# Six attention units a round in the chunk rounds, chunk norms ahead of the key maxima, and softmax divisions spread over attention

## The chip, the cores and the metric

The kernel runs on 8 cores of one Trainium2 chip, each core on its own quarter of the query rows of one of two sequences. The time is device microseconds of the slowest core. The kernel before has a median of 1086.83 us over 3 runs (1086.26 to 1086.93).

## What is computed

One transformer layer on x of 2 x 4096 x 2048, cut to what matters:

```
cq  = layernorm(x @ w_dq)                    # 128 wide
q   = cq @ w_uq ; the last 32 of each head's 128 get rope         # 16 heads
ckv, kr = split(x @ w_dkv)                   # 128 + 64 wide
ckv = layernorm(ckv) ; kr = rope(kr)         # the keys' 64 rope columns, shared by 4 kv heads
k_nope, v = split(ckv @ w_ukv)
attn = softmax(causal(q k^T / sqrt(128))) v  # 16 query heads on 4 kv heads
x = layernorm(x + attn @ w_o)
x = layernorm(x + ffn(x))                    # two 2048 x 4096 matmuls on quantised values, relu squared
```

The exponentials of the softmax are taken against a bound on each query tile's scores (root of largest |q|^2 + |k|^2 norms) and not against the true row maximum. The bound is the same for a whole tile row, so its constant drops out in the division by the row sum.

## The kernel before, in words

**Chunk rounds.** Keys, values and queries are made in eight rounds r of 512 rows. A round's x comes as four pieces of 1024 KB over SP's queue into a ring of five slots; POOL casts each to bf16 (xT, six buffers, L465), and PE multiplies it with w_dkv and w_dq (`main`, L528, matmuls L549 and L554) into PSUM. `main(r, k, part)` is piece k of the round, split in "head" and "rest"; in piece 0 the rest must wait until DVE has normalised the tiles of round r-1 out of the same banks (zA, L1115). DVE does the layer norms and key rope (`norm`, L1068), ACT the reciprocal roots (`rstd`, L1481). PE transposes the results (`turn`, L560), DVE copies them (`turned`, L1121: zT, cqT, the keys' rope rows kr), PE makes the keys' other half (`knope`, L577) and ACT copies it (`keys`, L1498). The queries of round r-2 are made in round r: `uq_rope` (L585), `qrope` on DVE (L1133), `uq_nope` (L593) and `uq_turn` (L602) in two halves, each copied out of banks 5 and 6 by ACT (`qcopy`, L1488) before the next half may start.

**Bounds.** Keys are squared on ACT (`ksquare`, L1505), queries on ACT for rounds 0 and 1 (`qsquare`, L1492) and on POOL later (L453, two halves). PE sums them (`norms`, L612), DVE takes the maximum (`kqred`, L1148) and turns it into a bound (`bound_of`, `bound_rows`, `bound_spread`, L1153 to L1173) with a root and an exponential on ACT (`root`, `bound_exp`, L1515, L1520) and a broadcast on PE (`bound`, L636) between. Four such bounds cover query tiles 0, 1, 2 to 4 and 5 to 7.

**Attention.** There are 32 groups n (8 query tiles of 4 kv heads), each a row of units: a unit is the scores of one or two key tiles (`scores`, L645), their exponential on ACT (`exps`, L1527, matched line L1534), and the product with the latents z (`values`, L682). Units of groups 0 to 9 hold one tile of 512 columns (62 of them, `SINGLE` is 62); later ones hold two (252). Up to unit 40 (`LONE`) all scores use one PSUM bank, so `scores(k)` waits for the exponential of unit k-1; then two. PE's order is written out by hand: `step()` (L737) issues the next scores and the values of the unit before. In rounds 4 to 7 there are 9, 10, 10 and 10 steps. After the rounds, the last queries and the last keys are made between 23 more single units, then a loop runs over the double ones. When a group's last unit is done DVE copies its accumulator (`unnormed`, L1179).

**Beside the double units** three things run by unit number: `UNIT_AT` places 64 products of w_uv and w_o on PE (`unit`, L701, copied by DVE, L1203), `SUM_AT` 48 sums of FFN weights on DVE (`wsums`, L1205, 2.28 us each, units 64 to 301), and `SUMS` the divisions. A division is `sums` on PE (L717, matmul L725), `weigh` on DVE (L1183: reciprocal and a diagonal, L1192), two units later `spread` on PE (L729, matmul L731) and `normed` on DVE (L1196). Each division's first matmul waits for the division before it (`BEFORE`). Before, groups 0 to 9 are divided from unit 70 on, between the due ones, one every third unit: 18 divisions stand before unit 128 and 13 behind it inside attention.

Output projection, layer norm, quantisation and FFN follow.

Of the kernel before, what the change touches and what calls it, by code (L numbers as in the profile page):

```python
# [69 lines left out]
LONE, SINGLE = 40, 62  # L70


def attention_pairs():
    pairs = []
    for n in range(4 * OWN):
        i = n // 4
        if n < 10:
# [7 lines left out]
        for r, (tiles, diag) in enumerate(runs):  # L85
            k = len(pairs)
            at0 = k % 2 * 1024 if k >= SINGLE else 512 if k > LONE and k % 2 else 1536
            pairs.append(Pair(n, tiles, diag, r == 0, r == len(runs) - 1, at0))
# [5 lines left out]
assert LAST_OF[7] == LONE - 1 and LAST_OF[9] == SINGLE - 1  # L94
# [59 lines left out]
def _write(c):  # L154
# [28 lines left out]
    with top:  # L183
# [138 lines left out]
        BOUND_BANK = (7, 7, 7, 6)  # L322
        BOUND_IN = {4: 0, 5: 1, 8: 2}
# [18 lines left out]
        def slot_bank(n):  # L342
            return 4 if n < 10 else 4 + n % 2
# [46 lines left out]
        with nc.Block() as blk:  # L390
# [55 lines left out]
            def _(p):  # L446
# [14 lines left out]
                for n in range(32):  # L461
# [8 lines left out]
                    if r_ >= 5 and k_ < 2:  # L470
                        qsquare(r_ - 3, k_)
# [54 lines left out]
            def _(e):  # L526
# [33 lines left out]
                def turn(r):  # L560
# [4 lines left out]
                    else:  # L565
                        e.wait_ge(consts, NCONST)
                    for j in range(4):
# [17 lines left out]
                def uq_rope(r):  # L585
                    e.wait_ge(dve1, c("dve1", "cqT", r))
                    e.wait_ge(dve1, c("dve1", "kqred", r - 1) if r else c("dve1", "kr", 0))
                    if r + 2 in BOUND_IN:
                        e.wait_ge(act1, c("act1", "bexp", BOUND_IN[r + 2]))
# [3 lines left out]
                def uq_nope(r, half):  # L593
                    if half:
                        e.wait_ge(act1, c("act1", "qc", r, 0))
# [16 lines left out]
                def norms(j):  # L612
# [3 lines left out]
                    elif j == 7:  # L616
                        e.wait_ge(dve1, c("dve1", "qrope", 7))
                    else:
# [63 lines left out]
                def values(k):  # L682
                    p_ = PAIRS[k]
                    e.wait_ge(act2, c("act2", "exp", k))
                    if p_.first and p_.n >= 12:
                        e.wait_ge(dve2, c("dve2", "o", p_.n - 2))
                    elif p_.first and p_.n == 11:
# [58 lines left out]
                for r in range(NCH):  # L746
                    early = r >= 4
                    main(r, 0, "head")
                    if r >= 5:
                        step()  # L750
                    main(r, 0, "rest")
                    if r in BOUND_IN:
                        bound(BOUND_IN[r])
                    if early:
                        step()
# [30 lines left out]
                    if early:  # L786
                        step()
# [5 lines left out]
                assert lead[0] == LONE - 1  # L793
                step()
                bound(2)
# [3 lines left out]
                step()  # L799
# [20 lines left out]
                uq_turn(7, 0)  # L820
                step()
# [10 lines left out]
                for k in range(SINGLE - 2, NP_ + 5):  # L832
# [4 lines left out]
                    if k == 66:  # L837
                        norms(8)
                    elif k == 72:
                        bound(3)  # L840
# [12 lines left out]
                def out(t, k):  # L853
# [6 lines left out]
                    if k == 0 and t == 2:  # L860
                        e.wait_ge(dve2, c("dve2", "ot", 9))
# [171 lines left out]
            def _(v):  # L1033
# [34 lines left out]
                def norm(r, free=None):  # L1068

                    lo, hi = sorted(pair_of(r))  # L1070
                    b = BOUND_IN.get(r + 1)
# [40 lines left out]
                    for k in turn_order:  # L1112
# [98 lines left out]
                norm_frees = {4: 2, 5: 4}  # L1211
                later = {4: ((), (0,), (1,)), 5: ((3,), (), ()), 6: ((), (), (5,)), 7: ((), (6,), ())}
                for r in range(1, NCH):
                    norm(r - 1, norm_frees.get(r - 1))
                    if r == 1:
                        wuq_scaled()
                    after_norm, after_rope, after_turn = later.get(r, ((), (), ()))
                    for n in after_norm:
                        unnormed(n)
# [8 lines left out]
                unnormed(7)  # L1228
                qrope(6)
                turned(7)  # L1230
                kqred(6)
                qrope(7)
                unnormed(8)
                kqred(7)
                o_at = {LAST_OF[n] + 1: n for n in range(9, 32)}
                for k in range(SINGLE - 2, len(PAIRS) + 5):
                    if k == 67:
                        kqred(8)
                        bound_of(3)
                    elif k == 70:  # L1240
                        bound_rows(3)
                    elif k == 74:
# [221 lines left out]
            def _(a):  # L1464
# [80 lines left out]
                for r in range(NCH):  # L1545
                    early = r >= 4
                    if r >= 5:
                        step()
                    if r in BOUND_IN:
# [224 lines left out]
```

## Time and profile before

| | |
|---|---|
| median of 3 runs | 1086.83 us |
| the profiled execution | 1084.3 us |
| its span, slowest core (core 6) | 1082.8 us |
| the eight cores' spans | 1074.1 to 1082.8 us |
| PE busy | 973.4 us (90%) |
| DVE busy | 676.7 us (62%) |
| ACT busy | 473.2 us (44%) |
| POOL busy | 277.0 us (26%) |

The profile is one execution on the slowest core, times from the span's start. Rounds 0 to 7 run to 162.9 us, attention to about 505 us, the rest is projection and FFN. A row's idle time in square brackets is the time that its engine stood before it, with what ended it. A slice of the page is a fortieth of the span, 27.1 us. In tables of stretches the columns are the stretch, its length, busy us of each engine with the number of its instructions, PE's granted clock as a share of 2.4 GHz, DMA share and GB/s.

### The profile page before, as it was taken

To read this page: it belongs to the slowest core of one execution; us is meant where nothing else is said; L and a number is where in the kernel's file an instruction comes from. 1 tells how busy PE (TensorE), PEld (TensorE's weight loads), DVE (VectorE), ACT (ScalarE), POOL (GpSimd) and SP (SyncE) were. 2 spreads that over 40 slices of the span, in tenths; PEclk is the share of its full clock that TensorE was granted. 3 is DMA by queue.
4 is the path that set the end of the run, shared out by engine and by line. 5 is a ranking of instruction groups with operands and counts; after the bars stand their busy time and mean duration, and the time that the engine had idled before them with its cause. 6 is when DMAs were issued, how large, how long until landed. Compare 5 with 4: busy or idle time off the path is not lost.

```text
span 1082.8 us, 17067 instructions; the slowest of 8 cores (1074.1 to 1082.8 us)
## 1 busy us (share of the span) xinstructions
PE 973.4 (90%) x5356; PEld 475.5 (44%) x5356; DVE 676.7 (62%) x1000; ACT 473.2 (44%) x563; POOL 277.0 (26%) x156
## 2 busy tenths in 40 slices
PE   2677787777898999999999999999999999999996
PEld 1565563333333333333444544444444444444443
DVE  1366545477876677673788875555556898452444
ACT  1056566866898999997245111111111452000001
POOL 2454443411121222210011022222224203522200
PEclk9699897999999999999999999999999999999999
DMA  8997570365699799885958753444446804743133
GB/s 271 341 340 251 187 244 20 126 224 200 231 347 315 268 315 316 303 277 213 348 218 305 271 189 114 146 147 150 151 156 221 292 33 155 281 152 145 45 155 156
DMA packets 34499, 233.34 MB, mean 216 GB/s; under 512 B 3952, under 2 KB 4976, under 8 KB 6768
## 3 DMA queue, kind: packets, MB, share of 16 engines
q1 hardware_dynamic: 31536, 220.72, 57.7%
q10 hardware_dynamic: 2736, 10.49, 2.7%
q8 instruction: 49, 0.80, 0.3%
q0 software_dynamic: 144, 1.05, 0.2%
q14 instruction: 34, 0.28, 0.1%
HBM read 219.66 MB, written 12.58 MB: 214 GB/s over the span
## 4 chain that ended last, share of the span: by engine, by line
PE 77%; DVE 9%; issue 5%; DMA 4%; ACT 4%; POOL 0%; SPq 0%; DVEq 0%; ACTq 0%; POOLq 0%
PE ps L917 19%; PE ps L1004 15%; PE ps L674 10%; PE ps L863 10%; PE ps L696 9%; DMA ring<-x_pc 4%; PE ps L974 4%; PE ps L549 3%; PE ps L712 2%; ACT e L1534 2%; DVE dg L1192 1%; DVE hTi L1382 1%; DVE wsum L1208 1%; PE ps L608 1%; PE ps L731 1%
## 5 line engine op out<-in xcount | busy, mean ns | idle before, releaser
L1534 ACT ACTIVATE e<-ps,negB 128x1024 bf16<-128x1024 f32 (+3 forms) x314 | 295.2, 976 | 62.6 <-PE ps L674 39.3
L511 POOL TENSOR_SCALAR wq<-ring 128x2048 bf16<-128x2048 int32 x64 | 126.9, 1993 | 409.9 <-DVE ring L1277 189.8
L917 PE MATMUL ps<-xqA,wq 128*128 128x512 bf16 x1024 | 222.0, 379 | 1.0 <-ACT xqA L1618 1.0
L674 PE MATMUL ps<-q,kf 128*128 128x512 bf16 (+1 forms) x576 | 171.8, 367 | 26.6 <-ACT e L1534 24.8
L696 PE MATMUL ps<-e,zt 128*128 128x512 bf16 (+1 forms) x576 | 169.3, 368 | 1.3 <-ACT e L1534 0.6
L1004 PE MATMUL ps<-wq,hT 128*128 128x512 bf16 x768 | 165.9, 379 | 0.0
L917 PEld LDWEIGHTS ps<-xqA,wq 128*128 128x128 bf16 x1024 | 100.1, 98 | 121.2 <-issue 1.5
L500 POOL CAST wob<-ring 128x2048 bf16<-128x2048 f32 x32 | 61.2, 1921 | 218.5 <-PE ps L712 113.2
L1649 ACT ACTIVATE rl<-ps 128x512 f32<-128x512 f32 x64 | 38.2, 597 | 179.4 <-PE ps L917 163.6
L1004 PEld LDWEIGHTS ps<-wq,hT 128*128 128x128 bf16 x768 | 75.1, 98 | 90.6
L863 PE MATMUL ps<-wp,q 128*128 128x512 bf16 x512 | 112.3, 379 | 0.0
L1208 DVE TENSOR_REDUCE wsum<-ring 128x1 f32<-128x2048 f32 x48 | 109.2, 2275 | 0.0
L549 PE MATMUL ps<-wdkvb,xT 128*128 128x192 bf16 x512 | 67.0, 275 | 45.4 <-POOL xT L465 29.4
L674 PEld LDWEIGHTS ps<-q,kf 128*128 128x128 bf16 x576 | 50.2, 98 | 113.9 <-issue 88.9
L1347 DVE TENSOR_TENSOR hmx<-ps,hmx 128x512 f32<-128x512 f32 x62 | 42.8, 690 | 84.6 <-ACT rl L1649 84.5
L696 PEld LDWEIGHTS ps<-e,zt 128*128 128x128 bf16 x576 | 52.8, 98 | 52.2 <-issue 4.9
L863 PEld LDWEIGHTS ps<-wp,q 128*128 128x128 bf16 x512 | 49.7, 98 | 58.3
L1685 ACT ACTIVATE mv<-mv 128x1 f32<-128x1 f32 x8 | 1.6, 203 | 168.5 <-DVE mv L1452 168.5
L465 POOL CAST xT<-ring 128x2048 bf16<-128x2048 f32 x32 | 60.4, 1893 | 52.7 <-DMA ring<-x_pc 51.5
L549 PEld LDWEIGHTS ps<-wdkvb,xT 128*128 128x128 bf16 x512 | 47.4, 109 | 52.4 <-issue 49.0
L1391 DVE SCALAR_TENSOR_TENSOR y<-ps,srow,y 128x512 f32<-128x512 f32 x32 | 23.9, 748 | 67.1 <-PE ps L1004 62.1
L1203 DVE CAST wp<-ps 128x512 bf16<-128x512 f32 x64 | 43.8, 684 | 26.4 <-PE ps L712 26.4
(150 smaller groups left out, 1011.6 us busy)
## 6 DMA issues: line engine op xcount, KB each, us to landing
ring<-w_pc SPq DMA_DIRECT2D x128, 1024.0 KB, 7.0
ring<-x_pc SPq DMA_DIRECT2D x32, 1024.0 KB, 14.1
ring<-wo_pc SPq DMA_DIRECT2D x32, 1024.0 KB, 9.3
out_own<-y SPq DMA_DIRECT2D x7, 1024.0 KB, 3.9
y<-x_own SPq DMA_DIRECT2D x5, 1024.0 KB, 9.2
y<-x_dram ACTq DMA_DIRECT2D x4, 1024.0 KB, 8.6
x_dram<-yt ACTq DMA_DIRECT2D x3, 1024.0 KB, 4.4
yt<-x_own SPq DMA_DIRECT2D x2, 1024.0 KB, 23.7
```

The lines of the kernel that those rows point to most:

```text
L465: p.tensor_copy(xT[n % 6][:], ring[SLOT[("x", n)]][:]).then_inc(pool1, 1)
L500: p.tensor_copy(wob[n % 4][:], ring[SLOT[("wo", n)]][:]).then_inc(pool2, 1)
L511: p.tensor_scalar(wq[n % 8][:], ringi[SLOT[("wf", n)]][:], 1.0, -1.0, op0=ALU.min, op1=ALU.max).then_inc(pool4_, 1)
L549: i = e.matmul(ps[:, o_:o_ + 192], xT[n % 6][:, q_ * 512 + j * P:q_ * 512 + (j + 1) * P], wdkvb[:, dc * 192:(dc + 1) * 192], start=dc == 0 ...
L674: i = e.matmul(ps[:, at0 + o_:at0 + o_ + w], Kf[:, ko:ko + P], rhs, start=True, stop=not p_.diag)
L696: i = e.matmul(dst, zt[:, kt * P:(kt + 1) * P], E[k % 3][:, o_:o_ + w], start=p_.first and a == 0, stop=p_.last and a == len(p_.tiles) - 1)
L863: i = e.matmul(bank(k), Q4[t][:, h * P:(h + 1) * P], Wp[h][:, k * 512:(k + 1) * 512], start=h == 0, stop=h == H - 1)
L917: i = e.matmul(bank(bnk), wq[n % 8][:, k % 4 * 512 + b * P:k % 4 * 512 + (b + 1) * P], ap3(xqA, half * 4 * D + k * P, [[OWN * D, P], [D, 4 ...
L1004: i = e.matmul(bank(DOWN_BANK[oc][q]), hT[:, kb * 1024 + q * P:kb * 1024 + (q + 1) * P], wq[n % 8][:, k % 4 * 512:(k % 4 + 1) * 512], star ...
L1203: done2(v.tensor_copy(Wp[u // 4][:, u % 4 * 512:(u % 4 + 1) * 512], bank(6)), "wp", u)
L1208: done2(v.tensor_reduce(wsum[:, k:k + 1], ring[SLOT[item]][:], axis=AX.X, op=ALU.add, apply_absolute_value=True), "ws", k)
L1534: a.activation(E[k % 3][:, 0:p_.width], ps[:, p_.at0:p_.at0 + p_.width], AF.Exp, scale=CSC, bias=negB[:, p_.n:p_.n + 1]).then_inc(act2, 1)
```

## The change

- Early units are 6 in each of rounds 4 to 7 (24, `LONE` is 24), in place of 39; 27 single units follow between the rounds' end and the first double one. Groups of single units are 0 to 8 (51 units); group 9 is now of double units (6 for 11). 309 units in place of 314.
- On DVE, a round's norm writes z and cqb first; kqred, the bound's operations and the copies of finished groups stand behind. The third bound's spread moves behind the last `qcopy`.
- The first half of Q's copy goes from ACT to DVE, behind qrope. Both key squares of a round stand together at the start of ACT's round.
- POOL's query squares: both halves behind the fourth cast of a round, in place of one behind each of the first two.
- The bounds' broadcasts are placed elsewhere in PE's order (the first behind uq_nope, the second behind uq_turn, the third among the last queries); the first one uses bank 4.
- Divisions: group n above 8 two units behind its last; groups 0 to 8 one by one, each halfway between two later groups' ends.
- Products, weight sums and the fourth bound move 8 to 11 unit numbers forward, as the double units start earlier.

```diff
-LONE, SINGLE = 40, 62
+LONE, SINGLE = 24, 51
...
-        if n < 10:
+        if n < 9:
...
-UNIT_AT = {76 + 37 * u // 10: u for u in range(64)}
+UNIT_AT = {68 + 37 * u // 10: u for u in range(64)}
...
-    _at = 62 + 51 * _k // 10
+    _at = 52 + 51 * _k // 10
...
 def sums_order():
-    left, due, at, k = list(range(10)), list(range(10, 32)), {}, 70
-    while left or due:
-        if due and LAST_OF[due[0]] + 2 <= k:
-            at[due.pop(0)] = k
-            k += 3
-        elif left:
-            at[left.pop(0)] = k
-            k += 3
-        else:
-            k += 1
+    at = {n: LAST_OF[n] + 2 for n in range(9, 32)}
+    for n in range(9):
+        at[n] = (LAST_OF[2 * n + 12] + LAST_OF[2 * n + 13]) // 2 + 2
     return at
...
-        BOUND_BANK = (7, 7, 7, 6)
-        BOUND_IN = {4: 0, 5: 1, 8: 2}
+        BOUND_BANK = (4, 7, 7, 6)
+        BOUND_AFTER = {3: 0, 4: 1, 7: 2}
...
-                    if r_ >= 5 and k_ < 2:
-                        qsquare(r_ - 3, k_)
+                    if r_ >= 5 and k_ == 3:
+                        qsquare(r_ - 3, 0)
+                        qsquare(r_ - 3, 1)
...
                     main(r, 0, "head")
-                    if r >= 5:
-                        step()
                     main(r, 0, "rest")
-                    if r in BOUND_IN:
-                        bound(BOUND_IN[r])
-                    if early:
-                        step()
                     if r >= 2:
                         uq_rope(r - 2)
                         uq_nope(r - 2, 0)
-                    main(r, 1, "head")
+                    if r == 4:
+                        bound(0)
                     if early:
                         step()
+                    main(r, 1, "head")
                     main(r, 1, "rest")
...
                         uq_turn(r - 2, 0)
-                    if early:
-                        step()
+                    if r == 5:
+                        bound(1)
+                        main(r, 3, "head")
                     if r >= 1:
                         turn(r - 1)
-                    main(r, 3, "head")
+                    if r != 5:
+                        main(r, 3, "head")
...
                         norms(r - 2)
-                    if early:
-                        step()
                     if r >= 1:
                         knope(r - 1)
...
-                    if r >= 2:
-                        kqred(r - 2)
-                    if b is not None:
-                        bound_of(b)
                     rk = rkt[r % 2]
...
-                    if b is not None:
-                        bound_rows(b)
-                    if free is not None:
-                        unnormed(free)
                     v.wait_ge(act1, c("act1", "rstd", r))
...
+                    if r >= 2:
+                        kqred(r - 2)
                     if b is not None:
+                        bound_of(b)
+                    for n in free:
+                        unnormed(n)
+                    if b is not None:
+                        bound_rows(b)
+                    if b == 0:
                         bound_spread(b)
+
+                def qcopy(r):
+                    v.wait_ge(pe1, c("pe1", "q", r, 0))
+                    done1(v.tensor_copy(Q4[r][:, 0:1024], ps[:, 5 * 512:7 * 512]), "qc", r, 0)
...
-                later = {4: ((), (0,), (1,)), 5: ((3,), (), ()), 6: ((), (), (5,)), 7: ((), (6,), ())}
+                later = {4: ((), (), (0,)), 5: ((1,), (), (2,)), 6: ((3,), (), ()), 7: ((), (4,), ())}
...
+                    if r >= 2:
+                        qcopy(r - 2)
+                    if r == 5:
+                        bound_spread(1)
                     turned(r - 1)
...
-                def qcopy(r, half):
-                    a.wait_ge(pe1, c("pe1", "q", r, half))
-                    done1(a.activation(Q4[r][:, 1024 * half:1024 * half + 1024], ps[:, 5 * 512:7 * 512], AF.Copy), "qc", r, half)
+                def qcopy(r):
+                    a.wait_ge(pe1, c("pe1", "q", r, 1))
+                    done1(a.activation(Q4[r][:, 1024:2048], ps[:, 5 * 512:7 * 512], AF.Copy), "qc", r, 1)
```

## Rows read from the trace of the kernel before

**Rows 1.** The page's slices: PE, busy tenths in 40 slices of 27.1 us.

```profile
PE   2677787777898999999999999999999999999996
```

**Rows 2.** Stretches behind the rounds: length, busy us by engine, clock, DMA.

```profile
162.90:201.40 38.50, 28.29 (x188) 14.33 (x186) 17.46 (x49) 29.22 (x43) 15.21 (x10) 0.82 0.05 15
201.40:301.00 99.60, 80.85 (x444) 35.08 (x444) 78.09 (x97) 69.98 (x73) 19.31 (x11) 0.97 0.62 225
301.00:494.70 193.70, 181.36 (x900) 74.41 (x899) 137.12 (x134) 175.45 (x172) 42.04 (x22) 1.00 0.88 308
```

**Rows 3.** Stretches of rounds 2 to 7, norm and main pieces in turn.

```profile
67.32:72.89 5.57, 2.85 (x37) 2.07 (x35) 5.09 (x22) 3.76 (x6) 2.98 (x2) 1.00 1.01 343
72.89:80.23 7.34, 7.34 (x95) 6.79 (x96) 3.93 (x9) 4.64 (x4) 4.66 (x4) 1.00 0.99 336
80.23:87.21 6.98, 3.06 (x40) 2.12 (x39) 6.18 (x26) 3.76 (x6) 3.85 (x3) 1.00 1.00 336
87.21:99.90 12.69, 11.97 (x118) 10.03 (x119) 5.84 (x11) 8.48 (x11) 3.79 (x2) 0.87 0.99 319
99.90:111.53 11.63, 5.24 (x57) 3.18 (x55) 9.12 (x34) 6.12 (x10) 9.14 (x6) 0.91 0.35 135
111.53:125.28 13.75, 12.74 (x120) 10.36 (x120) 5.07 (x11) 6.61 (x10) 1.99 (x2) 0.83 0.77 240
125.28:133.55 8.27, 5.29 (x50) 2.86 (x48) 5.53 (x23) 6.08 (x11) 5.79 (x4) 1.00 0.11 18
133.55:143.70 10.15, 10.10 (x111) 8.24 (x112) 3.96 (x9) 6.63 (x9) 5.34 (x4) 1.00 0.85 267
143.70:151.24 7.54, 5.31 (x55) 3.22 (x53) 5.66 (x23) 4.08 (x8) 5.01 (x3) 1.00 0.57 211
151.24:162.88 11.64, 10.46 (x112) 8.37 (x112) 5.05 (x10) 8.41 (x12) 4.39 (x5) 1.00 0.69 266
```

**Rows 4.** Timeline of PE, the start of round 5's main piece.

```profile
111.53 0.32 PE L549 MATMUL ps<-wdkvb,xT 128*128 128x192 bf16 x1 [4.24 <-DVE cqb L1115]
```

**Rows 5.** Timeline of DVE in the norm piece ahead of round 5.

```profile
101.71 0.69 DVE L1181 CAST q<-ps 128x512 bf16<-128x512 f32 x1 [1.75 <-PE ps L696]
102.32 1.08 DVE L1075 BATCH_NORM_STATS2 bsA<-ps 128x6 f32<-128x128 f32 x5
...
103.93 0.66 DVE L1150 TENSOR_REDUCE kq<-ps 128x1 f32<-128x512 f32 x1
...
108.48 1.34 DVE L1166 TENSOR_TENSOR ex<-rt,constf 128x4 f32<-128x4 f32 x1
```

**Rows 6.** Groups by shape, 87.2 to 202 us: count, busy us, mean ns, idle before.

```profile
L1534 ACT ACTIVATE e<-ps,negB 128x512 bf16<-128x512 f32 x42 | 28.2, 687 | 10.9 <-PE ps L674 7.4 <-PE ps L677 3.1
...
L1490 ACT ACTIVATE q<-ps 128x1024 bf16<-128x1024 f32 x12 | 12.3, 1025 | 12.0 <-PE ps L608 12.0
```

**Rows 7.** Timeline of DVE: the 1st, 14th and last of 48 weight sums.

```profile
203.48 2.28 DVE L1208 TENSOR_REDUCE wsum<-ring 128x1 f32<-128x2048 f32 x1
...
299.43 2.28 DVE L1208 TENSOR_REDUCE wsum<-ring 128x1 f32<-128x2048 f32 x1
...
494.69 2.28 DVE L1208 TENSOR_REDUCE wsum<-ring 128x1 f32<-128x2048 f32 x1
```

**Rows 8.** Waits (us, times, longest) from 201.4 to 301, then 301 to 494.7.

```profile
PEld ps L725 <- issue: 14.8, 18, 2.1
PEld ps L731 <- issue: 8.2, 6, 3.2
...
PEld ps L725 <- issue: 7.2, 13, 1.9
PEld ps L731 <- issue: 4.0, 6, 1.1
```

**Rows 9.** Timeline of all engines: a division's diagonal beside a POOL cast.

```profile
215.63 1.90 POOL L500 CAST wob<-ring 128x2048 bf16<-128x2048 f32 x1 [3.89 <-DMA ring<-wo_pc]
...
215.82 2.25 DVE L1192 TENSOR_TENSOR dg<-constb,rec 128x512 bf16<-128x512 bf16 x1
```

More of the change, by code:

```diff
@@ L86, in attention_pairs @@
             k = len(pairs)
-            at0 = k % 2 * 1024 if k >= SINGLE else 512 if k > LONE and k % 2 else 1536
+            at0 = (k - SINGLE) % 2 * 1024 if k >= SINGLE else 512 if k > LONE and k % 2 else 1536
             pairs.append(Pair(n, tiles, diag, r == 0, r == len(runs) - 1, at0))
@@ L342, in slot_bank @@
         def slot_bank(n):
-            return 4 if n < 10 else 4 + n % 2
+            return 4 if n < 9 else 4 + n % 2
         def slot(n, b=None):
@@ L684, in values @@
                     e.wait_ge(act2, c("act2", "exp", k))
-                    if p_.first and p_.n >= 12:
+                    if p_.first and p_.n >= 10:
                         e.wait_ge(dve2, c("dve2", "o", p_.n - 2))
-                    elif p_.first and p_.n == 11:
+                    elif p_.first and p_.n == 9:
                         e.wait_ge(act1, c("act1", "qc", 7, 1))
@@ L791, in _ @@
                         step()
-                assert lead[0] == LONE - 1
+                assert lead[0] == LONE
                 step()
-                bound(2)
                 step()
@@ L798, in _ @@
                 uq_nope(6, 0)
-                step()
                 step()
@@ L820, in _ @@
                 uq_turn(7, 0)
+                bound(2)
                 step()
@@ L1066, in rope_table, with norm @@
                     return ap3(rk, at0 + 64 * s_, [[256, P], [64, m], [32, 2], [1, 32]])
-                def norm(r, free=None):
+                def norm(r, free=()):
                     lo, hi = sorted(pair_of(r))
-                    b = BOUND_IN.get(r + 1)
+                    b = BOUND_AFTER.get(r)
                     spots = [tile_at(r, j) for j in range(4)] + [own_at(r)]
@@ L1209, in wsums @@
                                           apply_absolute_value=True), "ws", k)
-                norm_frees = {4: 2, 5: 4}
-                later = {4: ((), (0,), (1,)), 5: ((3,), (), ()), 6: ((), (), (5,)), 7: ((), (6,), ())}
+                later = {4: ((), (), (0,)), 5: ((1,), (), (2,)), 6: ((3,), (), ()), 7: ((), (4,), ())}
                 for r in range(1, NCH):
-                    norm(r - 1, norm_frees.get(r - 1))
+                    after_norm, after_rope, after_turn = later.get(r, ((), (), ()))
+                    norm(r - 1, after_norm)
                     if r == 1:
                         wuq_scaled()
-                    after_norm, after_rope, after_turn = later.get(r, ((), (), ()))
-                    for n in after_norm:
-                        unnormed(n)
                     if r >= 2:
@@ L1227, in _ @@
                 norm(7)
-                unnormed(7)
                 qrope(6)
+                unnormed(5)
+                qcopy(6)
                 turned(7)
                 kqred(6)
+                unnormed(6)
                 qrope(7)
-                unnormed(8)
+                qcopy(7)
+                bound_spread(2)
+                unnormed(7)
                 kqred(7)
-                o_at = {LAST_OF[n] + 1: n for n in range(9, 32)}
+                o_at = {LAST_OF[n] + 1: n for n in range(8, 32)}
                 for k in range(SINGLE - 2, len(PAIRS) + 5):
-                    if k == 67:
+                    if k == 56:
                         kqred(8)
                         bound_of(3)
-                    elif k == 70:
+                    elif k == 59:
                         bound_rows(3)
-                    elif k == 74:
+                    elif k == 65:
                         bound_spread(3)
@@ L1546, in _ @@
                     early = r >= 4
[L1547 to L1550 removed]
                     if r >= 2:
                         ksquare(r - 2, 0)
+                        ksquare(r - 2, 1)
+                    if r - 1 in BOUND_AFTER:
+                        root(BOUND_AFTER[r - 1])
+                    if r == 4:
+                        bound_exp(0)
                     if early:
                         step()
[L1555 to L1556 removed]
                     if 1 <= r < NCH - 1:
@@ L1561, in _ @@
                     if early:
-                        step(3)
-                    if r >= 2:
-                        qcopy(r - 2, 0)
-                    if early:
-                        step(2)
-                    if r >= 2:
-                        qcopy(r - 2, 1)
+                        step(2)
+                    if r == 5:
+                        bound_exp(1)
+                    if early:
+                        step()
+                    if r >= 2:
+                        qcopy(r - 2)
                     if early:
@@ L1572, in _ @@
                     if early:
-                        step(2)
-                    if r + 1 in BOUND_IN:
-                        root(BOUND_IN[r + 1])
+                        step()
                     if r >= 1:
@@ L1579, in _ @@
                 a.dma_start(out=wuvf[:], in_=wuv_t).then_inc(wuv_landed, 16)
-                step()
-                bound_exp(2)
-                step()
+                step(2)
                 ksquare(6, 0)
                 ksquare(6, 1)
-                step(3)
-                qcopy(6, 0)
-                step(4)
-                qcopy(6, 1)
+                root(2)
+                step(6)
+                qcopy(6)
                 step(2)
+                step()
                 keys(7)
-                step()
+                step(2)
                 ksquare(7, 0)
@@ L1594, in _ @@
                 ksquare(7, 1)
+                bound_exp(2)
                 step(2)
-                qcopy(7, 0)
-                step(2)
-                qcopy(7, 1)
+                qcopy(7)
                 while lead[0] < len(PAIRS):
                     step()
-                    if lead[0] == 69:
+                    if lead[0] == 60:
                         root(3)
-                    elif lead[0] == 74:
+                    elif lead[0] == 65:
                         bound_exp(3)
```

18 lines of the change are left out of this document (8 added, 10 removed).

## The prediction

> **What bounds the kernel now.** I read the page's slices first: TensorE (PE) is nine tenths busy or more from slice 19 on, and seven to eight tenths from slice 3 to slice 9, where the chunk rounds and the first attention units run [rows 1]. So the time to be won lies before about 300 us. The table of stretches says how much. From the last x piece of the last round to the first unit of two tiles (162.9 to 201.4 us) PE is busy 28.3 of 38.5 us; from there to 301 us 80.9 of 99.6; from 301 to 494.7 us 181.4 of 193.7, with ACT busy 175.5, so the late stretch is nearly full on both [rows 2].
>
> The second table cuts the rounds into two kinds of piece [rows 3]. A **main piece** runs from the moment PE gets zA (the first normalised tiles and cqb) to the end of the round's last x matmuls; a **norm piece** from there to the next zA. Rounds 2 and 3 carry no attention and give the bare sizes: norm 5.57, main 7.34 us. Rounds 4 to 7 take 12.69, 13.75, 10.15 and 11.64 us in the main piece, with six units in each, and the norm pieces ahead of them 6.98, 11.63, 8.27 and 7.54. What ends a norm piece is DVE's cqb [rows 4]: PE sat idle 4.24 us before round 5. The DVE rows of that norm piece show why it is long [rows 5]: bn_stats started at 102.32, though the last x matmul ended near 99.9, because DVE had to wait for a finished group's last unit and copy its accumulator (L1181) first; and kqred (0.66), the bound's small operations and the bound's rows (1.34) stand between the statistics and cqb.
>
> **The change, part by part.** The sum is made against the profiled execution (1084.3 us, span 1082.8); the median of the runs is 1086.8, so 2.5 us are added at the end.
>
> *Norm pieces.* kqred, the bound's operations and the freed groups' copies move behind the z writes, and the groups that are still copied ahead of one (0 and 2) have their last units (2 and 8) in PE's order ahead of the round's last x matmuls. What is left is the piece ahead of round 3, 5.57, plus some 0.5 where ACT has a unit's exponential (0.69 [rows 6]) ahead of the rstd. So 5.6 + 3 x 6.1 = 23.9 against 6.98 + 11.63 + 8.27 + 7.54 = 34.4: **-10.5 us**. Bounds: 0, since ACT's rstd could become what is late next, and -12.
>
> *Main pieces.* Four units stand in a main piece in place of six. In round 6 six units cost (10.15 - 7.34) / 6 = 0.47 us each, in round 7 0.72; at 0.6 a main piece is 7.34 + 2.4 = 9.7. Round 4 keeps the wait for its first bound ahead of the first unit and ACT's square (add 1.8), round 5 its second bound (add 1.0): 11.5 + 10.7 + 9.7 + 9.7 = 41.6 against 48.2, **-6.6 us**. Bounds: -9 (no wait in rounds 4 and 5) and +6 (half clock, see the rivals).
>
> *The first half of Q's copy goes from ACT to DVE.* ACT pays 1.02 us for it [rows 6]. DVE took 0.69 for 512 such columns [rows 5] and 2.28 for 2048 read from SBUF [rows 7], so I take 1.22 for 1024. It stands between qrope and the copy of zT; PE has the turn, a half x piece, a unit and the second half of the x piece (about 2 us) to do before it needs either, so it costs nothing; without that cover it is 1.2 us a round. Another DVE operation on 512 columns took 2.25 us beside a POOL cast [rows 9], 1.56 more than the copy of 512; if the new copy suffered the same beside a POOL square, it would be 2.8, and six of them in the rounds could cost up to 9 us. That one reads two SBUF operands, the copy reads PSUM alone, so I keep 1.22. The Trainium skill ("SBUF — State Buffer", section "Who interferes with whom") says that a DVE instruction with two SBUF inputs waits for a GpSimd one that reads SBUF and one with at most one such input does not; by that rule the row agrees and the sum stays as it is.
>
> *Squares behind the casts on POOL.* Two squares of 1.9 us now stand behind the fourth cast of a round. POOL is busy 12.9 us in round 4 and 7.8 in round 5 [rows 3], runs casts ahead of PE, and the squares are wanted only at the norms after the round's last x piece: nothing. Without that lead 3.8 us a round would lie before the next cast. SP's order of transfers does not change; x pieces come at 336 to 343 GB/s where PE waits for little else [rows 3], 12.5 us for the four of 1024 KB of a round, under every round length here.
>
> *Rounds' end to the first unit of two tiles.* Before, 38.5 us with 23 units. After, 27 units; the third bound no longer stands ahead of the z writes, nor ahead of the uq work. ACT's load is 29.2 [rows 2], less two halves of 1.02, plus four units of 0.69: 29.9. It waits at the start for the norm and for the q chain either way. I take 36.5: **-2 us** (bounds +3, if the four units add fully, and -8.5, if ACT never waits).
>
> *Fifteen units moved, eleven single ones turned into six double ones.* Units of two tiles rise from 252 to 258. Their pace comes from the weight sums, which are tied to the unit number: unit 64 at 203.48, unit 128 at 299.43, unit 301 at 494.69 [rows 7], so 1.50 us a unit, then 1.13. Six more at 1.13: **+6.8 us**. The other four are in the piece above.
>
> *Divisions spread out.* Before, 18 of the 31 that stand inside attention fall before unit 128, every third unit. There PE's loader stood 14.8 + 8.2 = 23.0 us before the two matmuls of a division, 1.28 each; later 7.2 + 4.0 over 13, 0.86 each [rows 8]. All at 0.86: 18 x 0.42 = **-7.6 us**. Bounds: 0 (the stalls move along with the divisions) and -23.7, (1.50 - 1.13) x 64, the whole slowness of that stretch.
>
> Behind attention nothing changes and PE is full, so the shift is kept. Sum: -10.5 - 6.6 - 2 + 6.8 - 7.6 = -19.9. 1084.3 - 19.9 + 2.5 = **1067**. DVE is now part of every step; next late are DVE before uq_turn in rounds 4 and 5, then ACT's exponentials.
>
> **Rivals.**
> *The clock takes it back.* With four units fewer PE idles more in a norm piece. The piece 111.53 to 125.28 began after 4.24 us of idle, ran at a mean clock of 0.83 and took 13.75 us; the one from 133.55, full clock throughout, took 10.15 with as many units [rows 3, 4]. 3.6 us in each of four rounds takes back 14.4 of the sum: 1081. Against it: units, knope and the next head still fill most of a shorter norm piece; the one bare of units ran at 1.00. The Trainium skill ("TensorE: Matmul & The Clock Gate", section "What's actually happening") says that idleness halves PE's clock, from 2.4 to 1.2 GHz, and activity restores it. That rule speaks against a change that takes filling out of the rounds, and the trace agrees with it as far as 0.83 shows.
> *Divisions gain nothing.* Their stalls belong to a division (PE in order behind DVE's sum of 2.28 us) and go where it goes: -19.9 + 7.6 = -12.3, 1074.5.
> *The dense stretch goes to the late pace.* DVE is busy 78.1 of 99.6 us there, against 137.1 of 193.7 later [rows 2]; if that alone made 1.50 of 1.13, -23.7 stands in place of -7.6: 1051. Against it: the divisions still have to be done later, and the stretch holds the fourth bound.
> *Slower.* A round's length is set by a chain that the units merely hide in: DVE's order (norm, kqred, bound, freed copy, qrope and now a copy of 1.2, then zT and the keys). DVE is busy 15.0 us in round 4 [rows 3], 16.2 with the copy. If that chain or ACT's rstd holds the rounds and the stretch after them where they are, and the division stalls move along, then what remains is fifteen units left over: 6 x 1.13 + 4 x 0.69 = +9.6, 1096. It decides from the point at which rounds and tail give back under 9.6 us. For it: round 6 paid only 0.47 for a unit, so units were nearly free there. Against it: more than 2 us of each long norm piece is an operation that the change moves away.
> That the change does not do what it says is ruled out by the lists: 24 early units, first double one 51, and among the first 54 double units (62 to 115 before, 51 to 104 after) the divisions fall from 16 to 9.
>
> **Numbers.** Forecast 0.44; divisions nothing 0.15; late pace 0.12; clock 0.15; slower 0.14. The range leaves out the slower case and part of the late-pace one: 1053 to 1083; the forecast's own bounds are 1059 to 1075. 0.2% (2.2 us) is about what a measurement of this kernel can tell from no change. The slower case gives 0.14 of slower; the clock case's upper edge gives 0.04 of the same; the rest is 0.82 faster.
>
> **What would show it.** Norm pieces of about 6 us with bn_stats starting within 0.6 us of the last x matmul; main pieces of 10 to 11; first double unit near 182 us; unit 128 less than 85 us after unit 64; a pace of 1.13 afterwards; PE's clock 1.00 from round 5 on; the new DVE copy at 1.2 us. Wrong: norm pieces still over 8 us, a clock near 0.8 in each round, or a later stretch slower than 1.16 us a unit, which would mean that the divisions cost as much where they went.

## The result, and the profile after

The changed kernel takes 1060.43 us (median of 4 runs, 1059.91 to 1061.69) against 1086.83: a ratio of 0.976, interval 0.9741 to 0.9779. That is 26.4 us faster; the forecast was 1067, 20 us faster. Some executions of each kernel are 2% to 11% longer, with a lower granted clock on the cores of one die or of both, and all medians and ratios here leave them out. The changed kernel's profiled execution took 1060.8 us. The page and its slices of PE:

```profile
span 1059.2 us, 16972 instructions; the slowest of 8 cores (1052.2 to 1059.2 us)
...
PE   2577887799999999999999999999999999999996
```

PE is nine tenths busy from slice 9 on, where it was from slice 14 on before [rows 1]. The slowest core is now core 0; the rows of before are those of core 6, so the stretches are shown of core 6 again (columns as in [rows 2]): norm and main pieces in turn, from the norm piece ahead of round 3 to the main piece of round 7, then the stretch up to the first weight sum, and two of attention, cut at the 13th sum.

```profile
66.92:72.24 5.32, 2.76 (x36) 2.15 (x35) 4.84 (x21) 3.46 (x5) 2.48 (x3) 1.00 1.01 334
72.24:80.15 7.91, 7.50 (x95) 6.81 (x95) 5.32 (x11) 3.81 (x3) 5.22 (x4) 1.00 0.98 334
80.15:85.47 5.32, 2.97 (x40) 2.27 (x39) 4.84 (x21) 3.46 (x5) 2.67 (x2) 1.00 1.01 342
85.47:98.11 12.64, 9.78 (x108) 8.26 (x111) 7.33 (x16) 6.63 (x9) 6.87 (x6) 1.00 1.00 332
98.11:103.98 5.87, 4.21 (x49) 2.67 (x47) 5.39 (x28) 4.43 (x8) 3.74 (x3) 1.00 1.01 327
103.98:115.60 11.62, 10.76 (x111) 9.54 (x114) 8.45 (x17) 5.09 (x9) 10.29 (x8) 0.85 0.96 309
115.60:121.51 5.91, 4.26 (x48) 2.73 (x47) 5.43 (x22) 4.08 (x8) 4.14 (x3) 1.00 1.00 320
121.51:131.16 9.65, 8.97 (x107) 7.94 (x110) 6.30 (x12) 4.89 (x7) 7.83 (x6) 1.00 0.94 301
131.16:136.10 4.94, 4.30 (x44) 2.44 (x43) 4.46 (x21) 3.47 (x7) 2.76 (x3) 1.00 1.01 315
136.10:146.40 10.30, 9.41 (x107) 7.88 (x109) 6.45 (x12) 5.75 (x8) 1.41 (x2) 1.00 0.28 114
146.40:185.49 39.09, 28.22 (x206) 15.04 (x207) 19.08 (x54) 29.87 (x46) 19.06 (x12) 0.91 0.10 35
185.49:258.57 73.08, 65.65 (x361) 28.57 (x369) 55.76 (x69) 62.94 (x67) 15.44 (x8) 1.00 0.83 275
258.57:458.50 199.93, 188.56 (x940) 77.75 (x958) 147.07 (x159) 181.22 (x178) 41.85 (x22) 1.00 0.89 299
```

Norm pieces are now 5.32, 5.87, 5.91 and 4.94 us against 6.98, 11.63, 8.27 and 7.54 [rows 3]; main pieces 12.64, 11.62, 9.65 and 10.30 against 12.69, 13.75, 10.15 and 11.64. DVE's timeline ahead of round 5 shows the new order: a finished group's copy (L1175) still comes first, bn_stats start 1.05 us behind the last x matmul (98.11), cqb comes behind the rope, the key maximum after it [rows 5].

```profile
98.55 0.69 DVE L1175 CAST q<-ps 128x512 bf16<-128x512 f32 x1
99.16 1.08 DVE L1065 BATCH_NORM_STATS2 bsA<-ps 128x6 f32<-128x128 f32 x5
...
102.80 0.72 DVE L1097 TENSOR_SCALAR zt<-ps,mvA 128x128 bf16<-128x128 f32 x2
103.43 0.40 DVE L1097 TENSOR_SCALAR cqb<-ps,mvA 128x128 bf16<-128x128 f32 x1
...
104.39 0.68 DVE L1144 TENSOR_REDUCE kq<-ps 128x1 f32<-128x512 f32 x1
```

The weight sums tell the pace of units [rows 7]: the first stands at unit 53, the 13th at unit 113, the last at unit 291.

```profile
185.49 2.28 DVE L1202 TENSOR_REDUCE wsum<-ring 128x1 f32<-128x2048 f32 x1
...
258.57 2.28 DVE L1202 TENSOR_REDUCE wsum<-ring 128x1 f32<-128x2048 f32 x1
...
458.50 2.28 DVE L1202 TENSOR_REDUCE wsum<-ring 128x1 f32<-128x2048 f32 x1
```

So 73.08 us for 60 units, 1.22 each, where core 6 took 89.39 for 59 before, 1.52 each; afterwards 1.12, against 1.13. The waits of PE's loader ahead of a division's two matmuls, in these two stretches (us, times, longest):

```profile
PEld ps L720 <- issue: 7.1, 10, 1.7
PEld ps L726 <- issue: 0.9, 4, 0.3
...
PEld ps L720 <- issue: 10.5, 20, 1.5
PEld ps L726 <- issue: 1.0, 4, 0.3
```

In all 19.5 us, against 14.8 + 8.2 + 7.2 + 4.0 = 34.2 before [rows 8]. The late stretch holds seven divisions more than the one in [rows 8], 20 in place of 13, and its waits are about what they were.

Since single cores differ by a few us, the table below and the experiments use the mean of the eight cores, each measured on its own timeline: from zA of round 3 to the first weight sum, and from there to the last exponential.

| us, mean of 8 cores | before | after | difference |
|---|---|---|---|
| zA of round 3 to the first sum | 130.2 | 114.3 | -15.9 |
| first sum to attention's end | 299.95 | 291.67 | -8.3 |
| median of the kernel | 1086.8 | 1060.4 | -26.4 |

The first two lines are of the profiled executions, 1084.3 and 1060.8 us, which lie 23.5 us apart.

### The profile page after: what moved, and what is told of

Its sections match the earlier page's. It is cut to its first block, busy times and chain, and to the rows that moved or that the text cites. A ratio compares the mean times of both kernels' runs of the same rounds, so it can differ in the third digit from the quotient of the medians.

```text
span 1059.2 us, 16972 instructions; the slowest of 8 cores (1052.2 to 1059.2 us)
## 1 busy us (share of the span) xinstructions
PE 962.4 (91%) x5281; PEld 472.6 (45%) x5356; DVE 678.1 (64%) x1008; ACT 464.2 (44%) x550; POOL 276.9 (26%) x156
## 3 DMA queue, kind: packets, MB, share of 16 engines
q0 software_dynamic: 144, 1.05, 0.3%
## 4 chain that ended last, share of the span: by engine, by line
PE 70%; DVE 11%; issue 7%; DMA 5%; ACT 4%; SPq 1%; POOL 1%; DVEq 0%; ACTq 0%; POOLq 0%
PE ps L907 20%; PE ps L994 16%; PE ps L669 10%; PE ps L691 9%; DMA ring<-x_pc 4%; PE ps L964 4%; PE ps L853 3%; ACT e L1533 2%; PE ps L707 2%; PE ps L543 2%; DMA ring<-w_pc 1%; DVE ring L1276 1%; DVE sc L1317 1%; DVE hTi L1381 1%; DVE yt L1303 1%
## 5 line engine op out<-in xcount | busy, mean ns | idle before, releaser
L669 PE MATMUL ps<-q,kf 128*128 128x512 bf16 (+3 forms) x560 | 163.9, 362 | 17.0 <-ACT e L1533 13.1
L691 PE MATMUL ps<-e,zt 128*128 128x512 bf16 (+3 forms) x565 | 163.1, 363 | 3.4 <-DVE q L1175 1.0
L994 PEld LDWEIGHTS ps<-wq,hT 128*128 128x128 bf16 x768 | 75.1, 98 | 90.6
L1276 DVE TENSOR_SCALAR ring<-ring,rsdnv 128x2048 int32<-128x2048 f32 x32 | 49.5, 1558 | 19.2 <-DMA ring<-w_pc 19.2
```

The lines of the kernel that those rows point to most:

```text
L669: i = e.matmul(ps[:, at0 + o_:at0 + o_ + w], Kf[:, ko:ko + P], rhs, start=True, stop=not p_.diag)
L691: i = e.matmul(dst, zt[:, kt * P:(kt + 1) * P], E[k % 3][:, o_:o_ + w], start=p_.first and a == 0, stop=p_.last and a == len(p_.tiles) - 1)
L994: i = e.matmul(bank(DOWN_BANK[oc][q]), hT[:, kb * 1024 + q * P:kb * 1024 + (q + 1) * P], wq[n % 8][:, k % 4 * 512:(k % 4 + 1) * 512], star ...
L1276: done(v.tensor_scalar(ringi[s_][:], ring[s_][:], (rsupv if n < 32 else rsdnv)[:], None, op0=ALU.mult), "wint", n)
```

## The experiments

All but one start from the changed kernel (1060.4 us). Times are medians; R is the ratio to the kernel before on the same chip.

**Divisions packed again.**

```diff
-    at = {n: LAST_OF[n] + 2 for n in range(9, 32)}
-    for n in range(9):
-        at[n] = (LAST_OF[2 * n + 12] + LAST_OF[2 * n + 13]) // 2 + 2
+    left, due, at, k = list(range(9)), list(range(9, 32)), {}, 59
+    ...  # as before: one every third unit, the due ones first
```

> The changed kernel with the divisions of groups 0 to 8 packed as before: one every third unit from unit 59 on, between the due ones. Nothing else differs. Theory (the packed divisions made the stretch behind the first double units slow; where they are spread they cost little): the pace from unit 53 to unit 113 goes from 1.22 back to about 1.5 us, late pace 1.10 to 1.12, and the kernel takes 1075 to 1079 us, ratio to the kernel before 0.989 to 0.993. Rival A (the stretch is faster for another reason, such as the fourth bound's place or group 9's double units): the pace stays near 1.22 and the time within 2 us of 1060. The prediction's term (7.6 us) gives 1068.

Measured 1074.0, R 0.9884 (0.9864 to 0.9903): 13.6 us slower. Units 53 to 113 took 88.9 us against 72.95 (1.48 and 1.22 each), the rest 198.3 against 200.9; the sum of both is 13.3. Rounds and the stretch behind them did not change. The pace was as expected, the time 1 us under the range, since the late stretch gains 2.6 when the divisions leave it. Core 6 of this kernel, the stretch of units 53 to 113, and the loader's waits in it:

```profile
187.60:276.50 88.90, 71.64 (x404) 31.23 (x405) 66.10 (x91) 63.39 (x67) 14.98 (x8) 0.98 0.64 225
```

```profile
PEld ps L727 <- issue: 15.7, 17, 2.3
...
PEld ps L733 <- issue: 5.8, 7, 1.7
```

21.5 us against 8.0 of the spread ones. These 13.5 us are most of the 15.8 by which the stretch is longer on this core. They do not add up with it one to one, since other waits of the loader changed too: at the weight products 3.9 us against 1.5, at the next scores 11.8 against 16.7.

**The spread rule in the kernel before.** The new `sums_order` with groups 0 to 9 in the kernel before, nothing else.

> The kernel before with the new rule for divisions alone (groups 0 to 9 each halfway between two later groups' ends). Theory (packed divisions are the cause, about 18 us): 1067 to 1071 us, ratio 0.982 to 0.986, pace from unit 64 to 123 from 1.51 to about 1.22. Prediction's term: 1079, ratio 0.993. Rival (divisions cost the same wherever they stand): 1085 to 1088, ratio 0.998 to 1.001, with a late pace above 1.16 us.

Measured 1076.0, R 0.9902 (0.9879 to 0.9925): 11 us faster than before, between the two values. Units 64 to 123 took 76.9 in place of 87.8 us (8 cores), later ones 1.1 us more. The step of the prediction had 7.6. Attention as a whole is 9.5 us shorter (299.95 to 290.44), against 13.3 for the same step in the changed kernel, so the spread has no one price.

**Is it DVE's load?** Packed and spread divisions, with the first 12 weight sums over an eighth of their columns.

```diff
-                    done2(v.tensor_reduce(wsum[:, k:k + 1], ring[SLOT[item]][:], axis=AX.X, op=ALU.add,
+                    done2(v.tensor_reduce(wsum[:, k:k + 1], ring[SLOT[item]][:, 0:256 if k < 12 else D], axis=AX.X, op=ALU.add,
```

> The changed kernel with packed divisions (as in after_dense_div) and the first 12 weight sums, units 53 to about 110, taken over 256 of 2048 columns only, so that DVE is free of 12 x 1.9 = 23 us there; the sums' value is left wrong. The pace from unit 53 to 113 was 1.48 packed and 1.22 spread. Theory (PE waits in order at a division's two matmuls for DVE, which stands in a 2.28 us sum): pace 1.15 to 1.25 with packed divisions. Rival (a division every third unit is too close for its chain over PE and DVE, whatever else DVE does): 1.40 or more.

> The changed kernel, divisions spread, with the same 12 sums over 256 columns. If DVE's sums hold up even the spread stretch, the pace from unit 53 to 113 goes from 1.22 to 1.12 or less, as later; if ACT and PE already set it, it stays at 1.19 to 1.22.

Packed: 1062.1 us, 12 sums' stretch 76.4 (pace 1.27), attention 292.5 us from the first sum. Spread: 1059.5, attention 289.25. So packing costs 13.3 us with full sums and 3.3 with thin ones: ten of the thirteen need DVE's full sums. The thin ones are both shorter and 23 us less work, so whether it is the length of one sum or the load of DVE was not told apart. A pace of 1.27 is just outside the theory's range; some 3 us belong to the closeness itself. With spread divisions the pace fell to 1.18 (70.6 us), between the two expectations: the sums still cost 2.4 us there.

**A density between.** `k += 5` for `k += 3` in the packed rule.

> The changed kernel with a division every fifth unit from unit 59 on until the early groups are done (unit 159), a density between packed and spread. Theory (the loss comes from DVE being overfull: 1.24 us a unit packed, 1.0 to 1.1 at this density against ACT's and PE's 1.13): little loss, 1061 to 1064, pace from 53 to 113 about 1.25 to 1.30. Rival (each division beyond its group's own costs the same, so cost goes with their number only): the same total as when spread, within 1 us of 1060. Rival (loss goes with closeness in proportion): 1067 or so, half of the packed loss of 13.5.

Measured 1065.8, R 0.9794 (0.9759 to 0.983); attention 296.2 us, 4.6 more than spread. The pace from unit 53 to 113 was 1.29, as expected. The time lies between the theory's 1064 and the last rival's 1067, but neither number nor mean closeness explains the traces: the stretch of units 53 to 113 holds 11 divisions here, 10 when spread and 17 when packed, and takes 77.6, 72.95 and 88.9 us, so one division more goes with 4.6 us. From unit 113 to 159 ten divisions in place of six cost 3.4 us, which come back behind, where five fewer stand. Where a division falls seems to count as well. The weight sums stand 5.1 units apart, so a division every fifth unit meets nearly the same place beside a sum each time; that this is the reason was not tried and stays open.

**Maxima ahead of z.** `kqred` and `bound_of` moved back ahead of the key rope.

> The changed kernel with the key maximum (kqred) and the bound's small operations put back ahead of the key rope and the z writes in the norm; freed copies and the bound's rows stay behind. Theory (DVE's own order sets zA): each norm piece from 4.9 to 5.9 us grows by 0.7, those ahead of rounds 4 and 5 by 1.5 to 2.5, in all 4 to 6 us: 1064 to 1067, ratio 0.979 to 0.982. Rival (ACT's root of the variance is what comes last at zA, and DVE has slack ahead of it): under 1.5 us, 1060 to 1062.

Measured 1065.2, R 0.980 (0.9766 to 0.9834): in the theory's range, with an interval too wide to size it. The trace (8 cores) shows where it goes, though it is of the fastest execution, 1061.6 us: the norm pieces ahead of rounds 3 to 7 grow from 27.4 to 33.6 us, but the main pieces shrink from 53.1 to 48.3, 3.3 of it in round 4 (a mean that differs by up to 1.2 us between traces of variants that leave this round alone). From the last x matmul of round 2 to that of round 7 it is 1.5 us more. So in this execution most of what the order takes from a norm piece it gives back at two other waits, the first bound's and uq_rope's on kqred. Neither theory had this. How much stays is open: the mean span of the eight cores is 3.3 us longer than in the changed kernel over all executions counted, the slowest core 4.8.

**First bound's broadcast later.** In round 4 `bound(0)` stands behind piece 1, the second unit behind the head of piece 2.

> The changed kernel with the first bound's broadcast moved in PE's order of round 4 from ahead of the first unit to behind piece 1, and the second unit behind the head of piece 2. Theory (PE stands some 3 us at this broadcast with its clock falling to half, and 14.7 us of round 4's main piece against 10.2 in round 5 is that wait and its aftermath): main piece of round 4 12 to 13 us, time 1.5 to 3 us shorter, 1057.5 to 1059.5, ratio 0.973 to 0.975. Rival (the chain from this bound to the first exponential sets the round, wherever PE waits): 14.5 us again, 1060 to 1061.

Measured 1060.9; round 4's main piece 15.0 us (14.7 in the changed kernel), as the rival had it. PE now stood at most 0.64 us at the broadcast but 1.4 to 1.9 us at the first exponentials, and six cores again ran the piece at a granted clock of 0.78 to 0.89 (15.4 to 16.3 us); the two at 1.00 took 13.0 and 13.2, against 12.6 and 13.0 for such cores of the changed kernel. So the move saved neither the chain nor the clock. The wait is a chain, shown here on core 0 of the changed kernel, whose zA came at 86.82 (timeline of all engines):

```profile
89.91 0.29 ACT L1517 ACTIVATE rt<-rt,tiny 128x1 f32<-128x1 f32 x1 [0.99 <-DVE rt L1154]
89.94 1.89 POOL L458 CAST xT<-ring 128x2048 bf16<-128x2048 f32 x1 [0.52 <-DMA ring<-x_pc]
90.31 1.54 DVE L1160 TENSOR_TENSOR ex<-rt,constf 128x4 f32<-128x4 f32 x1 [0.49 <-ACT rt L1517]
91.99 0.56 PE L636 MATMUL ps<-ex,onesf 128*128 128x4 f32 x2 [3.12 <-DVE ex L1160]
```

Its broadcast comes 5.2 us behind zA; an exponential and a scaling follow before the first unit's exponential can run.

**Q's first half back on ACT**, ahead of the round's fourth unit.

> The changed kernel with the first half of Q's copy back on ACT, ahead of the round's fourth unit (behind the third), and in the last two chunks between the units as before. Theory (the DVE copy of 1.23 us is covered and ACT's 1.02 us is covered in the rounds too, but ACT is the busier engine behind them): main pieces within 0.3 us of 10, stretch from the last x matmul to the first double unit 1 to 2 us longer: 1061 to 1063. Rival (ACT sets the rounds' pace): each main piece grows by about 1 us, 1064 to 1066. Rival (the DVE copy delays zT and the keys): the rounds get shorter, 1057 to 1059.

Measured 1063.5, R 0.9782 (0.9765 to 0.9799): rounds 3 to 7 take 75.7 against 75.1 us, the stretch behind them 41.0 against 39.2. That is the theory's place and nearly its size, 0.5 us over its range: the move is worth 2 to 3 us, most of it behind the rounds, where ACT is loaded. In the rounds the copy's place shifts time between the pieces: with it on ACT the norm pieces are 1.2 us shorter in all and the main pieces 1.5 us longer, those of rounds 5 and 7 10.8 where 10 was expected.

**Fourth bound at the old distances.** Root, exponential, broadcast and scaling at units 58, 63, 61 and 63 in place of 60, 65, 62 and 65 in the loops.

> The changed kernel with the fourth bound's steps at the distances from the first double unit that the kernel before had: root behind unit 57's exponential in place of 59's, broadcast at 61 for 62, exponential behind 62 for 64, scaling at 63 for 65. Theory (the 4 us by which the first twelve weight sums of the changed kernel are still quicker than those of the kernel before with spread divisions are this bound's wait on ACT and PE): units 53 to 72 take 3 to 4 us longer, 1063 to 1065 us, ratio 0.979 to 0.980. Rival (group 9's double units or the later start of the weight products make the 4 us): no change, 1060 to 1061.5, 0.976.

Measured 1061.3, R 0.9736 (0.967 to 0.9801), within the rival's range. The first two sums stand 11.6 us apart in place of 10.2; attention is 1.5 us longer in the trace. The theory's sign, under half of its size. So some 2 us of its 4 stay without a tested cause.

**Seven units in rounds 6 and 7; squares back between the casts; both.**

> The changed kernel with seven units in rounds 6 and 7 (one more between head and rest of piece 0) and two fewer right behind the rounds; the copy of group 4 stands behind the z writes of its round. Theory (a unit in a round costs 0.5 to 0.7 us of PE, one behind the rounds about as much of ACT, so two units moved change little): rounds 6 and 7 longer by 1 to 2 us, stretch behind them shorter by 1 to 2, time within 1 us of 1060.5. Rival A (units are nearly free in the rounds, as rounds are set by DVE's chain): rounds unchanged, 1058 to 1059.5. Rival B (the seventh unit stands in the way of zA and of the square): rounds 3 us longer, 1062 to 1063.

> The changed kernel with POOL's query squares back behind the first and second cast of a round. Theory (POOL's casts run ahead of PE, so their place does not matter): 1060 to 1061 us, ratio 0.976, no new wait of PE on a cast. Rival (the squares wait there for the queries of the round before and hold up the casts): waits of the x matmuls on POOL in rounds 5 to 7, 1062 to 1064.

> The changed kernel with seven units in rounds 6 and 7 and POOL's squares back behind a round's first two casts, the two variants that were not slower. Each moved the rounds by less than 1 us. Theory (rounds are at their floor: PE's work and DVE's norm chain): 1058.5 to 1060.5, within 0.2% of the changed kernel. Rival (the two add up): 1057 to 1058.5.

Measured 1059.8, 1059.4 and 1059.4 (R 0.972, 0.9715, 0.9741, each with 0.004 to 0.009 either side): all within 0.1% of the changed kernel, which is less than a measurement tells. With seven units the rounds were not longer and the stretch behind them 0.5 us shorter, so a seventh unit seems nearly free there, as that run's first rival had it. The squares' place made no difference that can be told. The last of the three has the best median of all, and no claim is made on it.

## Why the prediction was right, and where it was not

The forecast of 1067 lies 6.5 us above the measured time, well within its range. Of these, 3.6 are the sum (-19.9 against the 23.5 between the profiled executions) and 2.9 the step from a profiled execution to the median, put at +2.5 and in the changed kernel -0.3. The sum itself came near partly by luck. In the mean of the eight cores the rounds and the stretch behind them gave 15.9 us where 19.1 was forecast, and attention 8.3 where 0.8 was: two misses of opposite sign. The terms, on core 6, from which they were forecast, and in the mean:

- **Norm pieces** (-10.5): -12.4 on core 6 (34.4 to 22.0), -12.7 in the mean. The freed copies and DVE's order were named rightly. But of the part that comes from the order of the maxima much is given back in the main pieces, as shown above; the term was right in its own column and too large as a gain. Moving the freed copies alone, and taking out units alone, were not tried: their parts rest on the traces.
- **Main pieces** (-6.6): -4.0 on core 6 (48.2 to 44.2), -3.6 in the mean; round 3, not in the sum, became 0.6 longer. Rounds 5 to 7 were sized well (30.1 forecast, 30.5 in the mean). Round 4 was put at 11.5 and took 12.6 on core 6 and 14.7 in the mean, longer than the 13.0 before. The step that missed: "keeps the wait for its first bound ahead of the first unit and ACT's square (add 1.8)". At full clock the piece is 1.3 us longer than forecast, with the chain behind the z writes; the other six cores add 1.9 us to the mean, at a lower clock (see the rivals) and most with a longer wait; core 4, with the same wait as core 7, took 2.0 us more than it. How long PE stands at this chain's broadcast, 1.1 to 3.9 us, is set by two tiny operations that POOL's casts hold up (last section).
- **Q's copy on DVE**: 1.22 to 1.23 us in all 64 cases of the eight cores (1.22 forecast), POOL busy or not.
- **Squares**: no cost found; put back between the casts, the kernel stays within 0.1%.
- **Rounds' end to the double units** (-2): from the last x matmul to the first sum 40.6 before, 39.1 after, on core 6: -1.5. In the mean of the cores it is 39.4 to 39.2: nearly nothing, so this term missed too. Core 6 had run it at a clock of 0.83 before; three cores at 0.91 took 38.3 to 38.8.
- **Six double units more** (+6.8): not tested alone. The changed kernel and the kernel before with spread divisions differ by 1.2 us from the first sum to attention's end. Behind the 13th sum five units more take 5.2 us more, as the pace has it; ahead of it one unit more takes 4.0 less (72.95 against 76.92). The fourth bound's place is 1.5 to 1.8 of that, the rest is open.
- **Divisions** (-7.6): here the sum went wrong. Attention was 8.3 us shorter in the mean (11.6 on core 6) where +6.8 - 7.6 = -0.8 was forecast. Undoing the spread alone cost 13.3 us. The mechanism was right and the size off: "All at 0.86". That price was read from the late stretch before, and it was taken for what a division costs anywhere; the same stretch now holds 20 divisions for 11.5 us of loader waits, 0.58 each, and the early one 10 for 8.0.
- One reading was off: PE is nine tenths busy from slice 14 on, not 19 [rows 1]. Nothing in the sum rests on it.

Of the signs named, the pace afterwards (1.12) and the new copy (1.23) came. Norm pieces were at 4.9 to 5.9 us, though the statistics ahead of round 5 started 1.05 us behind the last x matmul, not within 0.6. A clock of 1.00 came in rounds 5 to 7 on all cores but one each in rounds 5 and 6; the stretch behind them ran at 0.91 to 0.96.

**The rivals.** *Slower* did not come: rounds and the stretch behind gave 15.9 us. *Divisions gain nothing* did not either, by 13.3 us. *The clock takes it back* came in part, in round 4. On six of the eight cores its main piece ran at 0.77 to 0.88 and took 14.6 to 16.0 us; cores 6 and 7 had 1.00 and took 12.6 and 13.0. Cores 0 and 7:

```profile
86.82:102.80 15.98, 12.18 (x109) 10.53 (x112) 8.67 (x16) 6.79 (x9) 9.37 (x6) 0.79 1.00 333
```

```profile
83.45:96.42 12.97, 9.73 (x110) 8.24 (x111) 7.69 (x16) 6.63 (x9) 8.04 (x6) 1.00 0.99 335
```

Core 4 was granted 0.50, the lower of the two levels, from about 90 to 96.5 us, behind 2.17 us in which PE stood at the first bound's broadcast. Core 7 had stood there for 2.18 us and kept 1.00, so this wait alone does not decide it. Elsewhere one core each fell: core 6 in round 5 (0.85, 11.62 us; the others took 9.9 to 10.3), core 1 in round 6 (0.85, 11.30 us; the others 9.65). In all that is at most 2.3 us in the mean, of the 14.4 that this rival had. In round 5 the clock gave time back, since all eight cores had run it at 0.81 to 0.87 before. The Trainium skill's rule on PE's idle clock ("TensorE: Matmul & The Clock Gate", section "What's actually happening") agrees with the trace in direction: with shorter norm pieces PE is idle 1.7 us or less in each of those ahead of rounds 5 to 7 on core 6, and was up to 6.4 before [rows 3]. Which core falls, cores 4 and 7 do not tell.

The late-pace rival (-23.7) was too large, yet nearer to what happened in its stretch: 16.3 us on core 6. Its reason, the load of DVE, is borne out as far as thin sums took ten of the thirteen us away.

## What to carry to other kernels

When a small chain crosses two in-order engines, its cost depends on what the other engine happens to be doing at each crossing. Here it rose with how close the chains stood and with the sums that DVE had beside them, and probably with where they fell. Price it from a stretch of the density in question, or take it as a bound; an average from another density isn't a constant. And where work is moved off one wait, look for who waits for the moved work: here a key maximum moved behind the norm took 6 us from one column of the table and, in the execution traced, put 5 into the next.

## What had not been expected of the hardware

The bound's tiny DVE operations vary with what POOL does. In the fence above that shows the first bound's chain, the product of 4 columns (L1160) took 1.54 us and ended with the POOL cast that had begun 0.37 us before it. On core 1 of the kernel with the later broadcast the same operation had begun first (timeline of all engines):

```profile
89.78 0.16 DVE L1162 TENSOR_TENSOR ex<-rt,constf 128x4 f32<-128x4 f32 x1 [0.49 <-ACT rt L1519]
...
89.86 1.89 POOL L458 CAST xT<-ring 128x2048 bf16<-128x2048 f32 x1 [0.98 <-DMA ring<-x_pc]
```

0.16 us. On the eight cores of the changed kernel the chain's two products (L1152 and L1160) took 0.32 us together on core 6, where neither began inside a cast, and 3.08 on core 3, where both did; PE's wait at the broadcast was 0.78 us longer than their sum each time: 1.10 to 3.86 us. So the casts move PE's wait ahead of the first unit of round 4 by up to 2.8 us between cores of one execution. The Trainium skill's rule on two SBUF inputs, named in the prediction ("SBUF — State Buffer", section "Who interferes with whom"), fits: these products read both from SBUF.

The scaling behind them (L1167) has one tensor input, in SBUF, and was held up too: 0.17 us on the three cores where it started outside a cast, 0.93 to 1.41 on the other five, each time ending with the cast. Core 1 of the changed kernel:

```profile
88.41 1.89 POOL L458 CAST xT<-ring 128x2048 bf16<-128x2048 f32 x1 [0.56 <-DMA ring<-x_pc]
88.95 1.38 DVE L1167 TENSOR_SCALAR negB<-negB 128x4 f32<-128x4 f32 x1 [1.08 <-ACT negB L1522]
```

The prediction put that rule too simply, as one that spares every instruction with at most one SBUF input; that section of the Trainium skill excepts DVE's two-port modes. No run here shows the mode of this scaling. The copy of Q, which reads PSUM, was never held up.
